# Five of eighty gathered tiles as 352 single rows and 288 copied columns, two bodies in a loop round, and three transpose copies moved to ScalarE

## The chip, the cores and the metric

The kernel runs on one core of a Trainium2 chip. Five engines of the core take part, each with a queue of its own: TensorE (PE in the profile; PEld is its weight load), VectorE (DVE), ScalarE (ACT), GpSimd (POOL) and SyncE (SP). ScalarE and SyncE issue most of the transfers; ACTq and SPq stand for that issuing. The metric is the time of one execution on the device in microseconds, median of several runs.

## The reference

One layer of a graph network over 12,500 nodes and 212,500 edges sorted by their target node, all in float32.

```python
h = jnp.maximum(_layernorm(x, axis=-1), 0.0)                  # 12500 x 64
msg_in = jnp.concatenate([h[src], edge_attr_64], axis=1)       # 212500 x 128
msg = jax.nn.relu(msg_in @ W_pre + b_pre)
z_sum = segment_sum(msg, dst); deg = segment_sum(1, dst)
z = z_sum / jnp.maximum(deg, 1.0)[:, None]
h2 = jax.nn.relu(z @ W_up + b_up) + h
x = x + jnp.where(deg[:, None] > 0, h2, h)
```

For every edge the row `h[src]` has to be fetched: 212,500 rows of 256 bytes in no order.

## The kernel before, in words

**Tiling.** The edges go in 415 chunks of 512 (and a tail of 20). A chunk is four tiles of 128 edges: edge `4p + j` of the chunk stands in partition `p` of tile `j`. The first 15 chunks are written out; the other 400 are 20 bodies of `SC = 20` chunks, `u` from 0 to 19. Body 0 is written out, bodies 1 to 9 are one loop, then comes a block of code for the tail and some tests, and bodies 10 to 19 are a second loop on TensorE and VectorE. On SyncE, ScalarE and GpSimd one loop runs through.

**One chunk.** A ring of ten buffers `comb[k]` (`RING = 10`) takes each chunk: its left 64 columns are `h[src]`, its right 64 the edge's features. TensorE transposes the four tiles into PSUM (`turn`, L655), VectorE copies them to `comb_t` (`evacuate`, L1010), TensorE multiplies with `W_pre` (`multiply`, L661), VectorE takes the maximum with minus the bias into `msg` (`message`, L1016), and TensorE multiplies `msg` with a one-hot matrix of the targets (`sum_window`, L685; the one-hot is VectorE's L1003, the counts are L696). VectorE adds the window to the accumulator `acc` (`add_window`, L1031). TensorE's order is: turn chunk n, count n, sum n-1, multiply n. VectorE's is: evacuate n, one-hot n+1, add window n-1, message n. `comb_t`, `msg` and the PSUM banks have two buffers each. Twice in a body, at `u` = 6 and 16, a block of finished sums is staged and projected (L703, L704), and at `u` = 8 and 18 VectorE finishes it (`finish`, L1056 and after).

**Where the rows of h come from.** GpSimd gathers a tile with one indirect DMA (L495), four in a chunk, once the chunk ten before has been turned. In bodies 1 to 19 four of the eighty tiles of a body take other ways, each the last tile (`j = 3`) of its chunk:

- Chunks `u` = 3, 10 and 17 (`ROW_U`): 128 DMAs of one row each (L310). SyncE issues rows 0 to 55 of each tile, spread over its own work for seven or six chunks; ScalarE issues rows 56 to 127 (`fetch_tile`), in one go, once the chunk ten before has been turned. Row addresses are loaded to registers first, up to 28 at a time (L302).
- Chunk `u` = 18 (`COL_U`): VectorE copies 128 columns one by one out of a transposed copy of h in SBUF (`copy_columns`, L987), eight in each of the chunks 2 to 17, and picks the right half of each (`choose_half`, L995). `multiply_cols` uses them in place of the transposed tile. SyncE loads the table of halves at `u` = 7 (L409).

**What sets SyncE's order.** For each chunk it waits until the chunk ten before has been turned, issues the 128 KB of edge features (L325), then its part of the row DMAs, and at fixed places the loads and stores of the finished blocks. ScalarE does nothing in bodies 1 to 19 but `fetch_tile`; it evacuates the first 15 chunks (L583).

Of the kernel before, what the change touches and what calls it, by code (L numbers as in the profile page):

```python
# [5 lines left out]
def gnn_kernel(nc, x, src, dst, edge, W_pre, b_pre, W_up, b_up, out):  # L6
    f32, i32, bf16 = mybir.dt.float32, mybir.dt.int32, mybir.dt.bfloat16
    ALU, ACT, AX = mybir.AluOpType, mybir.ActivationFunctionType, mybir.AxisListType

    N, D = x.shape  # L10
    E, DE = edge.shape
    F = D + DE
    P = 128
# [24 lines left out]
    MIDDLE = BODIES // 2  # L38
    AT_MIDDLE = FIRST + SC * MIDDLE
    PAIRS = RAW // 2  # L40

# [6 lines left out]
    ROW_SP = 56  # L48
    ROW_LOAD = 28
    ROW_BY_SP, ROW_BY_ACT = 16 * ROW_SP, 16 * (P - ROW_SP)  # L50
# [14 lines left out]

    SP_PARTS = row_parts(0, ROW_SP)
# [5 lines left out]
    COL_U = (18,)  # L72
    COL_AT = (range(2, 18),)
    COL_AHEAD = (7,)
    COL_TILES, COL_LOAD = len(COL_U), 8
    COL_PART = P // len(COL_AT[0])
    assert all(len(at) * COL_PART == P and at[-1] < u for at, u in zip(COL_AT, COL_U))
    assert len({(U + u) % RING for u in ROW_U + COL_U} | {U - 1, RING - 1}) == ROW_TILES + COL_TILES + 2

# [48 lines left out]
    half_table = nc.dram_tensor("half_table", [BODIES, COL_TILES * P], f32)  # L128
# [3 lines left out]
    with ExitStack() as ctx:  # L132
        def sb(name, shape, dt=f32):
            return ctx.enter_context(nc.sbuf_tensor(name, shape, dt))

        def sem(name):
            return ctx.enter_context(nc.semaphore(name))
# [50 lines left out]
        row_src = acc[0:BODIES, 1, ZERO_PAST:ZERO_PAST + (ROW_TILES + COL_TILES) * CHUNK].bitcast(i32).rearrange(  # L188
            "i (r e) -> i r e", r=ROW_TILES + COL_TILES)
# [3 lines left out]
        col, col_h, col_half = ([sb(f"{name}{c}", [P, P]) for c in range(COL_TILES)] for name in ("col", "col_h", "col_half"))  # L193
        w_twice = sb("w_twice", [P, F])

        col_off, own_half = sb("col_off", [BODIES, COL_TILES * P], i32), sb("own_half", [P, 1])
# [25 lines left out]
        src_f, src_p, src_k, src_h = (t[0:BODIES, 0:COL_TILES * P] for t in (  # L222
            more_res[0][:, :, :].rearrange("p s f -> p (s f)"), xh, upd, more_xh[0][:, :, :].rearrange("p s f -> p (s f)")))
# [42 lines left out]
        col_half_in, cols_copied, col_h_made = ([sem(f"{name}{c}") for c in range(COL_TILES)]  # L266
                                                for name in ("col_half_in", "cols_copied", "col_h_made"))
# [48 lines left out]
        def _(sp):  # L316
# [35 lines left out]
            for c, u in enumerate(COL_U):  # L352
                sp.dma_start(row_src[:, ROW_TILES + c, :], body_chunks[:, u, :]).then_inc(row_src_in, 16)
# [50 lines left out]
            def load_halves(i, c):  # L404

                if not isinstance(i, int) or i > 1:
                    sp.wait_ge(col_h_made[c], i - 1)
                    sp.sem_inc(col_loads_begun, 1)
                sp.dma_start(col_half[c][:, :], half_table[bass.ds(i, 1), c * P:(c + 1) * P].broadcast_to([P, P])  # L409
                             ).then_inc(col_half_in[c], 16)  # L410
# [12 lines left out]
            def load_body(i):  # L423
                first = isinstance(i, int) and i == 0
                for t in range(SB):
                    if t % 2 == 0:
                        load_next_idx(SB // 2 * i + t // 2, t // 2)
                    for u in range(t * U, (t + 1) * U):
                        load_next_edges(SC * i + (FIRST + u), (U + u) % RING)
                        rows_part(i, u)  # L430
                        if u in COL_AHEAD and not first:
                            load_halves(i, COL_AHEAD.index(u))
# [12 lines left out]
            sp.dma_start(half_table[:, :], src_h).then_inc(half_table_stored, 16)  # L445
# [3 lines left out]
            with sp.Fori(2, BODIES) as i:  # L449
                load_body(i)  # L450
# [94 lines left out]
        def _(act):  # L545
# [89 lines left out]
        def _(pe):  # L635
# [29 lines left out]
            def multiply_cols(n, k, c, uses):  # L665

                pe.wait_ge(evacuated, n + 1)
                for j in range(J - 1):
                    pe.matmul(ps_m[k % 2][:, j * F:(j + 1) * F], comb_t[k % 2][:, j, :], w_pre[:, :], start=True, stop=True)
                o = ps_m[k % 2][:, ROW_J * F:J * F]  # L670
                pe.matmul(o, comb_t[k % 2][D:F, ROW_J, :], w_pre[D:F, :], start=True, stop=False)
                pe.wait_ge(col_h_made[c], uses)
                pe.matmul(o, col_h[c][:, :], w_twice[:, :], start=False, stop=True).then_inc(multiplied, 1)  # L673
# [56 lines left out]
            def body(i):  # L730
                for u in range(SC):
# [4 lines left out]
                    if less and not first:  # L736

                        tiles = (SC // RING * J - 1) * i + (J * (k // RING + 1) + (0 if u >= less[0] else 1))
                        if u in ROW_U:
                            r = ROW_U.index(u)  # L740
                            pe.wait_ge(rows_by_sp[r], ROW_BY_SP * i)
                            pe.wait_ge(rows_by_act[r], ROW_BY_ACT * i)
# [24 lines left out]
            with pe.Fori(1, MIDDLE) as i:  # L767
                body(i)
# [15 lines left out]
            with pe.Fori(MIDDLE, BODIES) as i:  # L784
                body(i)
# [29 lines left out]
        def _(dve):  # L815
# [125 lines left out]
            dve.wait_ge(row_src_in, 16 * (1 + COL_TILES))  # L941
# [3 lines left out]
            dve.tensor_copy(src_f.rearrange("i (c p) -> i c p", c=COL_TILES), row_src[:, ROW_TILES:, ROW_J::J]  # L945
# [3 lines left out]
            def columns_of_sources():  # L949
# [3 lines left out]
                n, p, k, q = src_f, src_p, src_k, src_h  # L953
# [19 lines left out]
            def load_places(i, u, part):  # L973

                for c, at in enumerate(COL_AT):
                    if u in at:
                        first = COL_PART * (u - at[0]) + COL_LOAD * part
                        places = nc.values_load_multi_w_load_instructions(
                            bass.at_runtime_partition(col_off[0:1, c * P + first:c * P + first + COL_LOAD], i),
                            engines=[mybir.EngineType.DVE], min_val=0, max_val=PAIRS_OF_ROWS * P - 1,  # L980
                            skip_runtime_bounds_check_because="the sources are nodes")[1]
                        return [(c, e, place) for e, place in zip(range(first, first + COL_LOAD), places)]
                return []

            def copy_columns(columns):
                for c, e, place in columns:
                    copied = dve.tensor_copy(col[c][:, e:e + 1], node_cols[:, bass.ds(place, 1)])  # L987
                    if e == P - 1:
                        copied.then_inc(cols_copied[c], 1)

            def choose_half(i, c):
                dve.wait_ge(col_half_in[c], 16 * i)
                dve.sem_inc(halves_begun, 1)
                dve.wait_ge(cols_copied[c], i)
                dve.scalar_tensor_tensor(out=col_h[c][:, :], in0=col_half[c][:, :], scalar=own_half[:, 0:1], in1=col[c][:, :],  # L995
                                         op0=ALU.is_equal, op1=ALU.mult).then_inc(col_h_made[c], 1)
# [85 lines left out]
            def body(i):  # L1082
                with_cols = not isinstance(i, int)
                bases = {}
                one_hot(SC * i + FIRST, FIRST)
                for u in range(SC):
                    n, k = SC * i + (FIRST + u), FIRST + u
                    evacuate(n, k)
# [16 lines left out]
                    for part in range(1, COL_PART // COL_LOAD if with_cols else 0):  # L1105
                        copy_columns(load_places(i, u, part))
# [6 lines left out]
            with dve.Fori(1, MIDDLE) as i:  # L1113
                body(i)
# [35 lines left out]
            with dve.Fori(MIDDLE, BODIES) as i:  # L1150
                body(i)
# [65 lines left out]
```

## Time and profile before

| | before |
|---|---|
| median of 3 runs | 2022.42 us (2018.38 to 2027.19) |
| profiled execution | 2019.84 us |
| its span, first to last instruction | 2018.0 us |
| mean granted TensorE clock | 0.782 of 2.4 GHz |
| PE busy | 1573.1 us (78%) |
| POOL busy | 1503.8 us (75%) |
| DVE busy | 1159.7 us (57%) |
| ACT busy | 65.3 us (3%) |

The page counts no register, branch, wait or DMA-issuing instruction as busy, so ACT's 3% says nothing of its 4104 DMA issues, and SyncE has no share at all. "issue" as a releaser is time in which the engine waited for nothing that the profile shows. In the views of one line, x is the number of executions, followed by the shortest, the median and the longest in ns, and the first and last start in us.

### The profile page before, as it was taken

What the parts mean: (1) busy time and instruction counts of PE and PEld (TensorE: products, weight loads), DVE (VectorE), ACT (ScalarE), POOL (GpSimd) and SP (SyncE); (2) the same over time, 40 slices, a digit from 0 to 9 for tenths busy, and PEclk for the clock granted to TensorE, in tenths of its full rate; (3) what the DMA queues carried; (4) which work ended last, traced back from release to release, by engine and by line L of the source; (5) the groups of instructions that cost most, each with busy time, mean ns of one, the idle gap of its engine ahead of it and who ended that gap; (6) DMA issues with size and microseconds to landing.
All of it is one profiled execution on the core that took longest, in us unless ns stands there. A gap on an engine that the chain in (4) does not pass through costs nothing.

```text
span 2018.0 us, 53064 instructions
## 1 busy us (share of the span) xinstructions
PE 1573.1 (78%) x10747; PEld 1373.3 (68%) x10747; DVE 1159.7 (57%) x4635; ACT 65.3 (3%) x120; POOL 1503.8 (75%) x1593
## 2 busy tenths in 40 slices
PE   1789888888787888878878886868787877768678
PEld 0678777777676777767667675757676766667567
DVE  7456646565555556555557464646474655555556
ACT  6320000000000000000000000000000000000000
POOL 7777777777777777777777777777777777777773
PEclk9799767777777868687778687867786877787788
DMA  6333333323332323332333333232323332323231
GB/s 184 73 65 67 65 61 60 64 60 63 60 63 60 68 58 65 60 64 57 63 60 64 62 63 61 59 64 60 61 62 63 60 64 57 64 60 65 58 68 35
DMA packets 383115, 130.73 MB, mean 65 GB/s; under 512 B 353509, under 2 KB 356227, under 8 KB 382675
## 3 DMA queue, kind: packets, MB, share of 16 engines
q1 hardware_dynamic: 323830, 74.59, 17.5%
q0 software_dynamic: 50720, 52.01, 13.4%
q14 instruction: 340, 2.79, 0.5%
q10 hardware_dynamic: 8208, 1.07, 0.3%
q8 instruction: 17, 0.28, 0.1%
HBM read 121.08 MB, written 6.41 MB: 63 GB/s over the span
## 4 chain that ended last, share of the span: by engine, by line
SPq 62%; issue 18%; PE 11%; DVE 4%; POOL 1%; DMA 1%; ACTq 1%; ACT 1%; DVEq 0%; POOLq 0%
SPq L310 37%; SPq L302 11%; SPq L325 10%; PE bank L685 4%; PE bank L661 4%; POOL comb L495 1%; PE bank L655 1%; ACTq L310 1%; ACT nodes L560 1%; SPq L321 1%; SPq L396 1%; SPq L386 1%; PE bank L696 1%; SPq L387 1%; DMA h_part<-h_table 1%
## 5 line engine op out<-in xcount | busy, mean ns | idle before, releaser
L495 POOL DMA_INDIRECT comb<-h_table,src_idx x1524 | 1443.3, 947 | 466.3 <-issue 453.8
L685 PE MATMUL bank<-onehot,msg 128*128 128x64 f32 x3320 | 568.1, 326 | 23.9 <-DVE msg L1016 6.4
L661 PE MATMUL bank<-w_pre,comb_t 128*128 128x128 f32 x3168 | 561.4, 333 | 4.3 <-ACT comb_t L583 4.3
L685 PEld LDWEIGHTS bank<-onehot,msg 128*128 128x128 f32 x3320 | 504.4, 232 | 68.5 <-DVE msg L1016 42.2
L661 PEld LDWEIGHTS bank<-w_pre,comb_t 128*128 128x128 f32 x3168 | 498.9, 239 | 4.4 <-issue 4.4
L655 PE MATMUL bank<-ident,comb 128*128 128x128 f32 x1660 | 328.1, 333 | 201.8 <-DMA comb<-h_table,src_idx 97.9
L1010 DVE COPY comb_t<-bank 128x512 f32<-128x512 f32 x400 | 274.7, 687 | 298.4 <-PE bank L655 291.2
L1016 DVE TENSOR_TENSOR msg<-bank,b_neg 128x512 f32<-128x512 f32 x415 | 286.3, 690 | 225.0 <-PE bank L661 204.8
L655 PEld LDWEIGHTS bank<-ident,comb 128*128 128x128 f32 x1660 | 247.2, 174 | 225.4 <-issue 193.7
L696 PE MATMUL bank<-onehot,ones_half 128*1 128x64 bf16 x1660 | 129.1, 205 | 147.5 <-DVE onehot L1003 93.4
L696 PEld LDWEIGHTS bank<-onehot,ones_half 128*1 128x1 bf16 x1660 | 67.6, 86 | 245.5 <-issue 221.4
L1003 DVE TENSOR_TENSOR onehot<-bank,rel_cols 128x256 f32<-128x256 f32 x415 | 175.2, 422 | 101.9 <-issue 84.4
L987 DVE COPY col<-nodes 128x1 f32 x2432 | 221.2, 147 | 5.7 <-issue 4.7
L1031 DVE TENSOR_TENSOR acc<-acc,bank 128x128 f32 x415 | 119.5, 288 | 133.6 <-PE bank L685 122.5
L704 PE MATMUL bank<-b_last,sums 1*75 1x65 f32 x320 | 61.6, 277 | 0.0
L703 PE MATMUL bank<-w_up,sums 128*75 128x65 f32 x320 | 60.4, 276 | 0.1
L1056 DVE TENSOR_TENSOR xh<-x_part,h_part 75x256 f32<-75x256 f32 x40 | 16.8, 419 | 68.4 <-DMA h_part<-h_table 68.4
L495 POOL DMA_INDIRECT comb<-in_x_dram,first_idx x40 | 39.6, 990 | 13.8 <-issue 11.9
L703 PEld LDWEIGHTS bank<-w_up,sums 128*75 128x75 f32 x320 | 40.1, 166 | 11.2 <-DVE sums L1052 1.2
L704 PEld LDWEIGHTS bank<-b_last,sums 1*75 1x75 f32 x320 | 37.5, 159 | 12.9
L673 PE MATMUL bank<-w_twice,col_h 128*128 128x128 f32 x38 | 12.8, 433 | 42.7 <-DVE col_h L995 42.7
L673 PEld LDWEIGHTS bank<-w_twice,col_h 128*128 128x128 f32 x38 | 8.0, 261 | 46.7 <-DVE col_h L995 46.5
(134 smaller groups left out, 313.3 us busy)
## 6 DMA issues: line engine op xcount, KB each, us to landing
comb<-h_table ACTq DMA_DIRECT2D x4104, 0.2 KB
comb<-in_edge_attr_dram SPq DMA_DIRECT2D x415, 128.0 KB
comb<-h_table SPq DMA_DIRECT2D x3192, 0.2 KB
comb<-h_table,src_idx POOLq DMA_INDIRECT x1524
x_part<-in_x_dram SPq DMA_DIRECT2D x40, 75.0 KB
h_part<-h_table SPq DMA_DIRECT2D x40, 75.0 KB
out_dram<-res SPq DMA_DIRECT2D x40, 75.0 KB
nodes<-in_x_dram SPq DMA_DIRECT2D x3, 768.0 KB, 10.1
```

Of the source, the lines that this page charges most:

```text
L302: offsets = nc.values_load_multi_w_load_instructions(bass.at_runtime_partition(row_off[0:1, r, first:past], i), engines=[kind], min_val=0, ...
L310: eng.dma_start(comb[slot][p:p + 1, ROW_J, 0:D].bitcast(mybir.dt.uint8), h_bytes[bass.ds(offsets[p], D * 4)].rearrange("(a b) -> a b", a=1 ...
L325: sp.dma_start(comb[k][:, :, D:F], edge_chunks[bass.ds(n, 1), :, :, :].rearrange("c p j f -> (c p) j f")).then_inc(edge_in[k], 16)
L495: pool.indirect_dma_start(out=comb[k][:, j, 0:D], out_offset=None, in_=table[:, :], in_offset=bass.IndirectOffsetOnAxis(ap=index[:, j:j + ...
L655: last = pe.transpose(ps_t[k % 2][:, j * P:(j + 1) * P], comb[k][:, j, :], ident[:, :])
L661: last = pe.matmul(ps_m[k % 2][:, j * F:(j + 1) * F], comb_t[k % 2][:, j, :], w_pre[:, :], start=True, stop=True)
L685: last = pe.matmul(ps_w[k % 2][:, 0:WIN], msg[k % 2][:, j, :], onehot[k % U][:, j, :], start=(j == 0), stop=(j == J - 1))
L696: pe.matmul(ps_w[k % 2][0:1, WIN:2 * WIN], ones_half[:, :], upper[:, j, 1::2], start=(j == 0), stop=(j == J - 1))
L987: copied = dve.tensor_copy(col[c][:, e:e + 1], node_cols[:, bass.ds(place, 1)])
L1003: dve.tensor_tensor(onehot[k % U][:, :, :], ps_iota.unsqueeze(1).broadcast_to([P, J, WIN]), rel.unsqueeze(2).broadcast_to([P, J, WIN]), AL ...
L1010: dve.tensor_copy(comb_t[k % 2][:, :, :], ps_t[k % 2][:, :].rearrange("p (j e) -> p j e", j=J)).then_inc(evacuated, 1)
L1016: dve.tensor_tensor(msg[k % 2][:, :, :], ps_m[k % 2][:, :].rearrange("p (j f) -> p j f", j=J), b_neg[:, :].unsqueeze(1).broadcast_to([P, J ...
```

## The change

The tiles that GpSimd does not gather become five in eighty, so that it issues 75 indirect DMAs in a body where it issued 76.

- **Rows.** The last tiles of chunks 3 and 10 are rows as before; of chunk 17 only the rows 0 to 95 are (`MIXED = 96`). SyncE issues 48 of each tile (it was 56), ScalarE 80, 80 and 48 (it was 72 each): 352 rows in a body in place of 384.
- **Columns.** VectorE copies 288 columns in a body in place of 128: the last 32 of chunk 17's tile, and all of chunks 11 and 18. They are spread as sixteen in each of the chunks 0 to 17, eight where they stood before and eight behind `message`. The halves are one table of 288 columns, loaded at `u` = 12. `choose_half` runs at 11, 17 and 18.
- **Transposes.** The copy of the transposed chunk to `comb_t` moves from VectorE to ScalarE for the chunks `u` = 13, 0 and 7 (`ACT_EVAC`). Those are the chunks whose turning ScalarE waits for anyway before it may issue the next tile's rows into their buffer; the copy stands ahead of those rows.
- **Loops.** SyncE, ScalarE, TensorE and VectorE go through two bodies in a round. The block between the two loops now stands behind body 10, and body 11 is written out.

```diff
+    MIDDLE = BODIES // 2 + 1
...
-    ROW_SP = 56
+    ROW_SP = 48
+    MIXED = 96
+    ROW_PAST = (P, P, MIXED)
...
+    ACT_EVAC = tuple((u - RING) % SC for u in ROW_U)
...
-    COL_U = (18,)
-    COL_AT = (range(2, 18),)
-    COL_AHEAD = (7,)
+    COL_U = (ROW_U[-1], 11, 18)
+    COL_FIRST = (MIXED, 0, 0)
+    COL_SIZE = [P - first for first in COL_FIRST]
+    for c, chunks in enumerate(((15, 16), range(0, 8), (*range(8, 15), 17))):
+        for q in range(COL_SIZE[c] // COL_LOAD):
+            COL_PARTS[chunks[q // 2]].append((c, COL_FIRST[c] + COL_LOAD * q))
+    HALF_AHEAD = 12
...
+            def evacuate(n, k):
+                act.wait_ge(multiplied, n - 1)
+                act.sem_inc(act_rows_begun, 1)
+                act.activation(comb_t[k % 2][:, :, :], ps_t[k % 2][:, :].rearrange("p (j e) -> p j e", j=J), ACT.Copy
+                               ).then_inc(evacuated, 1)
+
             def fetch_tile(i, r):
-                act.wait_ge(turned, SC * i + (FIRST + ROW_U[r] - RING + 1))
+                n = SC * i + (FIRST + ROW_U[r] - RING)
+                act.wait_ge(turned, n + 1)
                 act.sem_inc(act_rows_begun, 1)
-                for first in range(ROW_SP, P, ROW_LOAD):
-                    past = min(first + ROW_LOAD, P)
+                if ROW_U[r] >= RING or not isinstance(i, int):
+                    evacuate(n, FIRST + ROW_U[r] - RING)
+                for first in range(ROW_SP, ROW_PAST[r], ROW_LOAD):
+                    past = min(first + ROW_LOAD, ROW_PAST[r])
...
-            with act.Fori(1, BODIES) as i:
+            for r in range(ROW_TILES):
+                fetch_tile(1, r)
+            with act.Fori(1, BODIES // 2) as i:
                 for r in range(ROW_TILES):
-                    fetch_tile(i, r)
+                    fetch_tile(2 * i, r)
+                for r in range(ROW_TILES):
+                    fetch_tile(2 * i + 1, r)
...
-                    evacuate(n, k)
+                    if not with_cols or u not in ACT_EVAC:
+                        evacuate(n, k)
...
                     message(n, k)
-                    for part in range(1, COL_PART // COL_LOAD if with_cols else 0):
+                    for part in range(1, len(COL_PARTS[u]) if with_cols else 0):
                         copy_columns(load_places(i, u, part))
```

ScalarE's queue in the loop, one row tile of the kernel before (`fetch_tile`, the loop's last):

```order
L604 REGISTER_ALU
L302 REGISTER_ALU
L302 TENSOR_LOAD row_off
L310 DMA comb<-h_table 1x256 x28
L302 REGISTER_ALU
L302 TENSOR_LOAD row_off
L310 DMA comb<-h_table 1x256 x28
L302 REGISTER_ALU
L302 TENSOR_LOAD row_off
L310 DMA comb<-h_table 1x256 x16
```

and the last two row tiles of the loop in the changed kernel:

```order
L622 ACTIVATE comb_t<-bank 128x512
L319 REGISTER_ALU
L319 TENSOR_LOAD row_off
L327 DMA comb<-h_table 1x256 x28
L319 REGISTER_ALU
L319 TENSOR_LOAD row_off
L327 DMA comb<-h_table 1x256 x28
L319 REGISTER_ALU
L319 TENSOR_LOAD row_off
L327 DMA comb<-h_table 1x256 x24
L628 REGISTER_ALU
L620 REGISTER_ALU
```

A tile of 80 rows has three loads of addresses, one of 48 rows has two, and the copy of the transposes stands ahead of each: a chunk's multiplication now waits behind all rows of the tile before.

VectorE's queue from one message to the next copy of the transposes, before:

```order
L1016 TENSOR_TENSOR msg<-bank,b_neg 128x512
L1008 REGISTER_ALU
L1010 COPY comb_t<-bank 128x512
L978 REGISTER_ALU
L978 TENSOR_LOAD col_off
L1003 ISA
L1003 TENSOR_TENSOR onehot<-bank,rel_cols 128x256
```

and in the changed kernel, in a chunk with sixteen columns:

```order
L1061 TENSOR_TENSOR msg<-bank,b_neg 128x512
L1022 REGISTER_ALU
L1022 TENSOR_LOAD col_off
L1031 ISA
L1031 COPY col<-nodes 128x1
...
L1031 COPY col<-nodes 128x1
L1053 REGISTER_ALU
L1055 COPY comb_t<-bank 128x512
L1022 REGISTER_ALU
L1022 TENSOR_LOAD col_off
L1048 ISA
L1048 TENSOR_TENSOR onehot<-bank,rel_cols 128x256
```

A load of eight places and eight copies of a column have come between the message and the next chunk's copy.

## Rows read from the trace of the kernel before

**Rows 1.** The page: the chain that ended last, by line.

```profile
SPq L310 37%; SPq L302 11%; SPq L325 10%; PE bank L685 4%; PE bank L661 4%; POOL comb L495 1%; PE bank L655 1%; ACTq L310 1%; ACT nodes L560 1%; SPq L321 1%; SPq L396 1%; SPq L386 1%; PE bank L696 1%; SPq L387 1%; DMA h_part<-h_table 1%
```

**Rows 2.** Waits of GpSimd: waiter and releaser, us in total, times, longest.

```profile
POOL comb L495 <- issue: 471.1, 1540, 1.6
POOL comb L495 <- PE bank L655: 11.3, 37, 0.3
```

**Rows 3.** The gather's line, L495.

```profile
L495 POOL DMA_INDIRECT comb<-h_table,src_idx x1524: 940/944/1242, 84.6 to 1991.6; - x191
```

**Rows 4.** SyncE's loop line, L449, and its waits from 279.6 to 1041 us.

```profile
L449 SPq ALU_OP  x18: 37/37/37, 340.6 to 1986.4; - x18
```

```profile
SPq L408 <- DVE col_h L995: 3.6, 1, 3.6
```

**Rows 5.** Waits of all engines, 1251.5 to 1929.9 us (seven bodies).

```profile
PE bank L655 <- DMA comb<-h_table: 69.3, 17, 9.0
```

**Rows 6.** Timeline of SyncE, one part of a row tile: start, us, what, count.

```profile
1705.71 2.73 SPq L310 DMA_DIRECT2D comb<-h_table  x8
```

**Rows 7.** Loads of row addresses, L302, 279.6 to 1041 us.

```profile
L302 ACTq TENSOR_LOAD <-row_off x73: 1235/1912/2177, 281.3 to 1034.3; - x73
L302 SPq TENSOR_LOAD <-row_off x63: 899/1802/2079, 291.0 to 1035.8; - x63
```

**Rows 8.** ScalarE: one row tile in the timeline, its evacuations (L583).

```profile
1640.80 27.70 ACTq L310 DMA_DIRECT2D comb<-h_table  x72
```

```profile
L583 ACT ACTIVATE comb_t<-bank x15: 571/597/598, 51.9 to 114.0; 128x512 f32<-128x512 f32 x15
```

**Rows 9.** Timeline of one chunk on VectorE at full clock.

```profile
1014.71 0.68 DVE L1010 COPY comb_t<-bank 128x512 f32<-128x512 f32 x1
...
1015.71 0.73 DVE L987 COPY col<-nodes 128x1 f32 x8
...
1016.93 0.69 DVE L1016 TENSOR_TENSOR msg<-bank,b_neg 128x512 f32<-128x512 f32 x1 [0.16 <-PE bank L661]
1017.54 0.68 DVE L1010 COPY comb_t<-bank 128x512 f32<-128x512 f32 x1
```

**Rows 10.** Loads of column places, L978, 279.6 to 1041 us.

```profile
L978 DVEq TENSOR_LOAD <-col_off x128: 592/599/784, 303.0 to 1039.4; - x128
```

**Rows 11.** Timeline of one chunk at half clock.

```profile
1005.50 1.06 PE L655 MATMUL bank<-ident,comb 128*128 128x128 f32 x4 [3.54 <-DMA comb<-h_table]
...
1010.37 1.06 PE L655 MATMUL bank<-ident,comb 128*128 128x128 f32 x4
1010.61 0.69 DVE L1016 TENSOR_TENSOR msg<-bank,b_neg 128x512 f32<-128x512 f32 x1 [1.32 <-PE bank L661]
1011.65 1.32 PEld L685 LDWEIGHTS bank<-onehot,msg 128*128 128x128 f32 x8
```

**Rows 12.** Waits of all engines, 279.6 to 1041 us (eight bodies).

```profile
DVE comb_t L1010 <- PE bank L655: 131.6, 96, 5.0
...
DVE msg L1016 <- PE bank L661: 83.9, 95, 1.4
...
PE bank L655 <- DMA comb<-h_table,src_idx: 80.5, 53, 3.6
```

**Rows 13.** Stretches: us, PE, PEld, DVE, ACT, POOL busy, PEclk, DMA share, GB/s.

```profile
279.60:1041.00 761.40, 626.38 (x4111) 544.11 (x4111) 437.87 (x1767) 0.00 (x0) 575.96 (x608) 0.77 0.31 62
```

```profile
1074.00:1101.00 27.00, 24.39 (x215) 21.43 (x215) 22.44 (x96) 0.00 (x0) 20.38 (x22) 1.00 0.32 67
```

**Rows 14.** Timeline: VectorE at the head of a loop round.

```profile
387.88 0.42 DVE L1003 TENSOR_TENSOR onehot<-bank,rel_cols 128x256 f32<-128x256 f32 x1 [2.43 <-issue]
```

**Rows 15.** The gather's group in body 0 (84 to 184.6), then 279.6 to 1041.

```profile
L495 POOL DMA_INDIRECT comb<-h_table,src_idx x80 | 75.7, 946 | 25.7 <-issue 24.5 <-PE bank L655 1.2
```

```profile
L495 POOL DMA_INDIRECT comb<-h_table,src_idx x608 | 576.0, 947 | 185.5 <-issue 180.9 <-PE bank L655 4.6
```

**Rows 16.** Timeline of the end: the last chunk's transposes.

```profile
2006.69 0.60 PE L655 MATMUL bank<-ident,comb 128*128 128x128 f32 x4
```

More of the change, by code:

```diff
@@ L64, in row_parts @@
         return parts
+    ACT_EVAC = tuple((u - RING) % SC for u in ROW_U)
     SP_PARTS = row_parts(0, ROW_SP)
     assert len(SP_PARTS) == SC and all((U + u) % RING not in (U - 1, RING - 1) for u in ROW_U)
-    COL_U = (18,)
-    COL_AT = (range(2, 18),)
-    COL_AHEAD = (7,)
[L75 to L78, printed above, removed]
+    COL_U = (ROW_U[-1], 11, 18)
+    COL_LOAD = 8
+    COL_FIRST = (MIXED, 0, 0)
+    COL_SIZE = [P - first for first in COL_FIRST]
+    COL_TILES, COL_ALL = len(COL_U), sum(COL_SIZE)
+    COL_PARTS = {u: [] for u in range(SC)}
+    for c, chunks in enumerate(((15, 16), range(0, 8), (*range(8, 15), 17))):
+        for q in range(COL_SIZE[c] // COL_LOAD):
+            COL_PARTS[chunks[q // 2]].append((c, COL_FIRST[c] + COL_LOAD * q))
+        assert chunks[-1] < COL_U[c] and len(chunks) * 2 * COL_LOAD == COL_SIZE[c]
+    HALF_AHEAD = 12
+    assert len({(U + u) % RING for u in ROW_U + COL_U} | {U - 1, RING - 1}) == ROW_TILES + COL_TILES - 1 + 2
     NK = N // P
@@ L220, in gnn_kernel @@
             [sb(f"more_{name}{e}", [MP, s, D]) for e, s in enumerate(MORE)] for name in ("x", "h", "xh", "res"))
-        src_f, src_p, src_k, src_h = (t[0:BODIES, 0:COL_TILES * P] for t in (
-            more_res[0][:, :, :].rearrange("p s f -> p (s f)"), xh, upd, more_xh[0][:, :, :].rearrange("p s f -> p (s f)")))
+        src_h = sb("src_h", [BODIES, COL_ALL])
+        src_f = sums[0:BODIES, :, :].rearrange("i c n -> i (c n)")[:, 0:COL_ALL]
+        src_p = stats[0:BODIES, :, :].rearrange("i k s -> i (k s)")[:, 0:COL_ALL]
+        src_k = col_off[:, :].bitcast(f32)
         deg_max = sb("deg_max", [NP, FS])
@@ L430, in load_body @@
                         rows_part(i, u)
-                        if u in COL_AHEAD and not first:
-                            load_halves(i, COL_AHEAD.index(u))
+                        if u == HALF_AHEAD and not first:
+                            load_halves(i)
                     if t == 0 and first:
@@ L448, in _ @@
             load_body(1)
-            with sp.Fori(2, BODIES) as i:
-                load_body(i)
+            with sp.Fori(1, BODIES // 2) as i:
+                load_body(2 * i)
+                load_body(2 * i + 1)
             for u in range(ROW_U[0]):
@@ L766, in _ @@
             pe.wait_ge(w_twice_made, 2)
-            with pe.Fori(1, MIDDLE) as i:
-                body(i)
+            with pe.Fori(0, (MIDDLE - 1) // 2) as i:
+                body(2 * i + 1)
+                body(2 * i + 2)
             pe.wait_ge(out_cols, 1)
@@ L783, in _ @@
             pe.wait_ge(tail_added, 2)
-            with pe.Fori(MIDDLE, BODIES) as i:
-                body(i)
+            body(MIDDLE)
+            with pe.Fori((MIDDLE + 1) // 2, BODIES // 2) as i:
+                body(2 * i)
+                body(2 * i + 1)
             pe.wait_ge(added, CHUNKS - LAST)
@@ L973, in load_places @@
             def load_places(i, u, part):
[L975 to L983, printed above, removed]
+                if part >= len(COL_PARTS[u]):
+                    return []
+                c, first = COL_PARTS[u][part]
+                at = sum(COL_SIZE[:c]) + first - COL_FIRST[c]
+                places = nc.values_load_multi_w_load_instructions(
+                    bass.at_runtime_partition(col_off[0:1, at:at + COL_LOAD], i),
+                    engines=[mybir.EngineType.DVE], min_val=0, max_val=PAIRS_OF_ROWS * P - 1,
+                    skip_runtime_bounds_check_because="the sources are nodes")[1]
+                return [(c, e, place) for e, place in zip(range(first, first + COL_LOAD), places)]
             def copy_columns(columns):
                 for c, e, place in columns:
-                    copied = dve.tensor_copy(col[c][:, e:e + 1], node_cols[:, bass.ds(place, 1)])
+                    at = e - COL_FIRST[c]
+                    copied = dve.tensor_copy(col[c][:, at:at + 1], node_cols[:, bass.ds(place, 1)])
                     if e == P - 1:
@@ L1082, in body @@
             def body(i):
-                with_cols = not isinstance(i, int)
+                with_cols = not (isinstance(i, int) and i == 0)
                 bases = {}
@@ L1112, in _ @@
             dve.wait_ge(nodes_swapped, TURNS)
-            with dve.Fori(1, MIDDLE) as i:
-                body(i)
+            with dve.Fori(0, (MIDDLE - 1) // 2) as i:
+                body(2 * i + 1)
+                body(2 * i + 2)
             dve.wait_ge(tail_in, 16 * 4)
@@ L1149, in _ @@
             dve.wait_ge(tail_added, 2)
-            with dve.Fori(MIDDLE, BODIES) as i:
-                body(i)
+            body(MIDDLE)
+            with dve.Fori((MIDDLE + 1) // 2, BODIES // 2) as i:
+                body(2 * i)
+                body(2 * i + 1)
             add_window(CHUNKS - 1, CHUNKS - 1, *load_bases(CHUNKS - 1, 1))
```

57 lines of the change are left out of this document (33 added, 24 removed).

## The prediction, made before the changed kernel had run

> **What bounds the kernel now.** I read the chain of waits first, then the waits of GpSimd and SyncE, then single chunks in the timeline. The busy shares don't help: TensorE leads with 78%, yet no line of its own has more than 4% of the chain, which is SyncE's issuing to 58% [rows 1].
>
> GpSimd never stands still. Its gathers are 0.30 us apart by its own issuing, and TensorE held it up for 11.3 us in the whole run [rows 2]. From the first gather of h at 84.6 us to the last at 1991.6 us there are 1523 steps, 1.252 us each [rows 3]: a body of 76 gathers takes 95.2 us.
>
> SyncE never stands still either. Seventeen rounds of its loop take 1986.4 - 340.6 = 1645.8 us, 96.8 us each, and in eight bodies it waited 3.6 us [rows 4]. That is longer than GpSimd's 95.2 us: it starts far ahead (up to ten chunks, the ring), loses 1.6 us in each body, and from the middle on TensorE waits for its rows, 69.3 us in seven bodies [rows 5]. The ring lets GpSimd run on, so the cost shows at the end: the last gather starts at 1991.6 us, the last chunk is turned only at 2006.7 us [rows 3, 16], and 11.3 us of closing work follow to 2018.0.
>
> So two limits lie beside each other: GpSimd's 95.2 us a body, and a backlog of TensorE, some 15 us at the end, that SyncE makes.
>
> **What the change takes away.**
> - GpSimd: one gather in each of 19 bodies, 19 x 1.252 = 23.8 us. Nothing covers it, since nothing else holds GpSimd.
> - SyncE: 24 row DMAs fewer in a body. Eight take 2.73 us [rows 6], 0.34 each: 8.2 us. Its loads of addresses become six of 24 (1.80 us, the median) where two of eight (0.90), four of 24 and two of 28 (2.08) stood [rows 7]: 13.2 - 10.8 = 2.4 us. One loop jump in two bodies: VectorE's costs 2.43 us [rows 14], so 1.2 us. Together 96.8 - 11.8 = 85.0 us a body. The larger table of halves is one DMA, as before, and has nine chunks until it is used.
>
> **What it adds.**
> - ScalarE. 72 rows with two of their loads take 27.70 us [rows 8]; less 1.91 and 1.24 for the loads (the median and the shortest) [rows 7] that is 0.34 a row. A tile of 80 rows: 27.3, two loads of 1.91, one of 1.8, some 0.5 of register work: 33.4 us. The tile of 48: 16.3 + 1.9 + 1.5 + 0.5 = 20.2 us. With half a jump that is 88 us a body; GpSimd's new pace is 75 x 1.252 = 93.9, so it fits. The three copies are 0.60 us each [rows 8]; the sequencer need not wait for them, so they cost between 0 and 1.8 us, and I take 0.5. What counts is their place. Seven chunks at GpSimd's new pace are 32.9 us, a tile of 80 is 33.4, so the second and the third copy may come 0.5 and 1 us late; behind the tile of 48, ScalarE has 28.2 us for 20.2 and is on time again. TensorE's multiplication waits behind it, and VectorE's message behind that.
> - VectorE. Eight more columns take 0.73 us [rows 9], their load of places 0.60 us [rows 10]. Ahead of the one-hot the load runs beside the copy of the transposes; behind the message it runs beside the message (0.69 us) but is issued only after it, and the columns wait for it. Between 0.73 (load hidden) and 1.4 us (nothing hidden) I take 1.1. A body: 18 x 1.1 = 19.8, two first parts more 1.5, two more choices of halves some 0.6, less three copies of 0.68 (2.0) and half a jump (1.2): 18.7 us. In the first eight bodies VectorE waits for TensorE's transposes and products alone 131.6 + 83.9 = 215.5 us [rows 12], 26.9 a body. That leaves 26.9 - 18.7 - 1.3 (shorter body) = 7 us.
> - A chunk at full clock takes 1017.54 - 1014.71 = 2.83 us now [rows 9], VectorE busy through but for 0.16. It becomes 2.67 + 1.1 = 3.8 us, VectorE's. At half clock it takes 1010.37 - 1005.50 = 4.87 us [rows 11], TensorE's. There the message ends at 1011.30, and the sums that begin at 1011.65 at half clock take some 2 us, longer than 1.1 + 0.68 for columns and copy: the second part is hidden.
> - TensorE. Products of columns now at three chunks in a body, a tile in two pieces at one of them: some 0.3 us each, 1 us.
>
> **Do TensorE and VectorE together still keep up?** The clock is 0.77 on the mean [rows 13], so 46% of the time at half: some 9 of 20 chunks slow, 11 at full clock. Eleven get 1.0 us longer: 11 us, plus 1 for the columns, less 1.2 for the jump. TensorE waits 80.5 / 8 = 10.1 us a body for gathered tiles [rows 12], and the new body is 1.25 us shorter. At this mixture it comes out 2 us short. But slow chunks follow upon idling: once TensorE has a backlog (1074 to 1101 us) its clock is 1.00 [rows 13], and a chunk is then 3.8 us against a pace of 4.7. So a backlog of a few chunks arises after loop jumps, finished blocks and the block in the middle, and is worked off. The ring has room for it, as the 15 us of now show, in which GpSimd lost nothing.
>
> **Columns beside gathers.** Body 0 copies no column: its gathers take 946 ns; later, with 128 a body, 947 [rows 15]. That is 0.1 us a body; for 288 copies I add 0.1 us, 2 us in all (0 to 4).
> By the Trainium skill ("SBUF — State Buffer", in "SBUF: two separate sides") a float32 copy on VectorE from SBUF to SBUF locks GpSimd out of their shared port, and it cannot write its descriptors; this would speak against the change. By that rule the trace should show the lock in the gather's duration, and it shows 1 ns.
>
> **The sum**, on the profiled span of 2018.0 us: gathers -23.8; columns beside gathers +2; end backlog, now 2006.7 - 1991.6 = 15.1 us, to 8 (it can't be under the 2.5 us of landing, and stays at 15 if nothing is caught up, so -12 to 0): -7. That makes 1989.2 us of span, 1991.0 with the 1.84 us outside it. The median of the runs lies 2.58 us above the profiled one: 1993.6, rounded 1994 us, 1.4% less than before.
>
> **The rivals.**
> - *A, the order on ScalarE takes GpSimd's place.* Where TensorE and VectorE need 29 us for the six chunks after the tile of 48, nothing is caught up and each body is 33.4 + 33.4 + 29 = 95.8 us. For it: both sides are within 1 to 3 us of the pace, and each late copy idles TensorE and costs clock. Against: a backlog raises the clock. Then 84.6 + 80 x 1.252 + 19 x 95.8 + 14 of end = 2019 us of span, about as before; half way, at 95, 2004.
> - *B, VectorE's columns make it slower.* The same chain, its place behind the message in 18 chunks: if the added part costs 1.4 us and VectorE's gaps let TensorE's clock fall to about 0.65, more chunks go at 4.87. With 14 of 20 slow, 14 x 4.87 + 6 x 4.1 = 92.8, and 5 us for projections, blocks and jumps make 98: 2061 us of span. It decides from 95.8 us a body on. For it: VectorE's margin of 7 us is the smallest of all. Against: at half clock TensorE is never idle, which brings the clock back.
> - *C, SyncE stays the bound.* It would have to lose 9 us a body to something unseen; 2005 to 2018 us.
> - *D, the lock on the port.* If each of the 160 more copies held GpSimd up for its 0.73 / 8 = 0.09 us [rows 9], 14.6 us a body: 84.6 + 100.2 + 19 x 108.5 + 14 = 2260 us. Rows 15 speak against it. This is the Trainium skill's rule above as a mechanism of this kernel.
>
> **How the numbers follow.** Forecast 0.60, A 0.20, B 0.11, C 0.04, D 0.01, something else 0.04. Within 0.5% (10 us) is about what a measurement here can't tell from no change. Faster than that: the forecast, half of A, most of C and of the rest, 0.75. Same: the other half of A, 0.13. Slower: B, D and a part of the rest, 0.12. The forecast's own range is 1986 to 2001 us; to leave out no more than 2 in 10, the range reaches into A, to 2015.
>
> **What would show it.** Right: GpSimd's gathers still 1.25 us apart and not held up by TensorE; SyncE's loop round of two bodies waiting again for turned chunks; no long waits of TensorE for rows; a chunk at full clock of 3.8 us with VectorE closed; the last turn within 10 us of the last gather. Wrong: TensorE waiting for ScalarE's copies by more than 2 us each, GpSimd waiting for turned chunks, a clock under 0.7, or a second column part far over 1.1 us.

## The result and the profile after

The changed kernel took 2064.7 us (median of 4), the kernel before 2020.4: a ratio of 1.0191, 95% interval 1.0168 to 1.0214. It is 1.9% slower where 1.4% faster was forecast. Measured again in another job it had 1.0255 (1.0218 to 1.0293). The profile shown below is from that second measurement, with a span of 2078.7 us. The two ratios differ by more than either interval allows, so that for this kernel differences between jobs under about 1% mean little. Kernels are compared below by their ratios to the kernel before in the same job; 1% is 20 us. Executions over 1.5% slower than the fastest of the same kernel are left out of the ratios but not out of the medians, and the profiles of the first measurement and of act_72 are of such slow ones.

| | before | changed |
|---|---|---|
| profiled span | 2018.0 us | 2078.7 us |
| PE busy | 78% | 81% |
| DVE busy | 57% | 72% |
| POOL busy | 75% | 72% |
| mean granted clock | 0.782 | 0.786 |
| last gather starts | 1991.6 us | 2023.7 us |
| from there to the end | 26.4 us | 55.0 us |

The chain that ended last, by line, of the changed kernel (to compare with [rows 1]):

```profile
PE 36%; DVE 18%; ACTq 17%; issue 15%; DVEq 12%; ACT 1%; DMA 0%; SPq 0%
ACTq L327 13%; PE bank L695 12%; PE bank L724 10%; DVEq L1022 9%; DVE col L1031 8%; PE bank L689 4%; ACTq L319 4%; DVE comb_t L1055 2%; PE bank L703 2%; PE bank L743 2%; PE bank L742 2%; PE bank L712 2%; PE bank L735 2%; DVE msg L1061 1%; DVE onehot L1048 1%
```

SyncE, 62% before (58% in three of its lines [rows 1]), has left it altogether. TensorE, VectorE (the loads of column places, L1022, and the columns, L1031) and ScalarE's row issuing stand there now.

The gather's line of the changed kernel, and waits of its engines (waiter and releaser, us in total, times, longest), to compare with [rows 2, 3]:

```profile
L512 POOL DMA_INDIRECT comb<-h_table,src_idx x1505: 938/944/1191, 84.1 to 2023.7; - x189
```

```profile
PE bank L695 <- DVE comb_t L1055: 101.2, 180, 1.1
...
POOL comb L512 <- PE bank L689: 55.1, 101, 11.4
...
PE bank L695 <- ACT comb_t L622: 30.1, 12, 16.4
```

The median gather is 944 ns as before, but there are 1939.6 us between the first and the last of 1505, 1.290 us each, not 1.252: TensorE held GpSimd up for 55.1 us, single waits up to 11.4. Another 28.2 us, in ten waits, GpSimd waited for the tables of indices, which SyncE loads in its turn. A wait that was not there before is 101.2 us of TensorE in front of its multiplication, for VectorE's copy of the transposes, and 30.1 us for ScalarE's.

SyncE's loop line and its waits for turned chunks (to compare with [rows 4]):

```profile
L465 SPq ALU_OP  x9: 33/33/41, 455.4 to 2017.7; - x9
```

```profile
SPq L342 <- PE bank L689: 350.3, 189, 14.2
```

SyncE is relieved indeed: it waits 350 us for turned chunks, 193.8 of them from 460 to 1900 us, where in the kernel before one wait of 0.8 us stands in that stretch. So its round now shows TensorE's pace: eight rounds of two bodies in 1562.3 us, 97.6 us a body. GpSimd could do one in 93.9. For some bodies the ring takes up the difference; then it is full, and GpSimd waits. The full ring is also what has to be worked off behind the last gather: the last chunk is turned at 2062.3 us, 38.6 after the last gather starts, 15.1 before [rows 16].

### The profile page after: what moved, and what is told of

Read it like the earlier page. It is cut to its first block, busy times and chain, and to the rows that moved or that the text cites. A ratio compares the mean times of both kernels' runs of the same rounds, so it can differ in the third digit from the quotient of the medians.

```text
span 2085.8 us, 58658 instructions
## 1 busy us (share of the span) xinstructions
PE 1707.8 (82%) x10861; PEld 1453.5 (70%) x10861; DVE 1490.1 (71%) x7657; ACT 99.3 (5%) x177; POOL 1485.9 (71%) x1574
## 4 chain that ended last, share of the span: by engine, by line
PE 40%; DVE 17%; ACTq 16%; issue 14%; DVEq 12%; ACT 1%; DMA 0%; SPq 0%
PE bank L695 12%; ACTq L327 12%; PE bank L724 11%; DVEq L1022 9%; DVE col L1031 8%; PE bank L689 5%; ACTq L319 3%; PE bank L703 2%; DVE comb_t L1055 2%; PE bank L743 2%; PE bank L735 2%; PE bank L742 2%; PE bank L712 2%; DVE msg L1061 1%; PE bank L710 1%
## 5 line engine op out<-in xcount | busy, mean ns | idle before, releaser
L512 POOL DMA_INDIRECT comb<-h_table,src_idx x1505 | 1425.7, 947 | 516.7 <-issue 437.5
L695 PE MATMUL bank<-w_pre,comb_t 128*128 128x128 f32 x2864 | 526.5, 341 | 137.7 <-DVE comb_t L1055 103.6
L724 PE MATMUL bank<-onehot,msg 128*128 128x64 f32 x3320 | 581.2, 331 | 39.6 <-DVE msg L1061 31.4
L1031 DVE COPY col<-nodes 128x1 f32 x5472 | 577.8, 151 | 41.4 <-issue 22.2
L724 PEld LDWEIGHTS bank<-onehot,msg 128*128 128x128 f32 x3320 | 517.8, 238 | 86.2 <-DVE msg L1061 56.2
L695 PEld LDWEIGHTS bank<-w_pre,comb_t 128*128 128x128 f32 x2864 | 453.5, 240 | 167.4 <-DVE comb_t L1055 129.9
L689 PEld LDWEIGHTS bank<-ident,comb 128*128 128x128 f32 x1660 | 265.3, 182 | 33.9 <-issue 19.3
L1055 DVE COPY comb_t<-bank 128x512 f32<-128x512 f32 x343 | 237.2, 692 | 42.5 <-PE bank L689 35.5
L622 ACT ACTIVATE comb_t<-bank 128x512 f32<-128x512 f32 x57 | 34.0, 597 | 1830.5 <-PE bank L689 1440.7
L703 PE MATMUL bank<-w_pre,comb_t 128*128 128x128 f32 x342 | 75.5, 379 | 9.5 <-DVE comb_t L1055 9.3
L703 PEld LDWEIGHTS bank<-w_pre,comb_t 128*128 128x128 f32 x342 | 64.4, 274 | 12.2 <-DVE comb_t L1055 11.9
L742 PEld LDWEIGHTS bank<-w_up,sums 128*75 128x75 f32 x320 | 38.6, 162 | 17.9 <-DVE sums L1097 7.9
L712 PE MATMUL bank<-w_twice,col_h 128*128 128x128 f32 (+1 forms) x114 | 37.5, 426 | 13.2 <-DVE col_h L1040 13.2
```

The source lines that it names most:

```text
L512: pool.indirect_dma_start(out=comb[k][:, j, 0:D], out_offset=None, in_=table[:, :], in_offset=bass.IndirectOffsetOnAxis(ap=index[:, j:j + ...
L689: last = pe.transpose(ps_t[k % 2][:, j * P:(j + 1) * P], comb[k][:, j, :], ident[:, :])
L695: last = pe.matmul(ps_m[k % 2][:, j * F:(j + 1) * F], comb_t[k % 2][:, j, :], w_pre[:, :], start=True, stop=True)
L724: last = pe.matmul(ps_w[k % 2][:, 0:WIN], msg[k % 2][:, j, :], onehot[k % U][:, j, :], start=(j == 0), stop=(j == J - 1))
L1031: copied = dve.tensor_copy(col[c][:, at:at + 1], node_cols[:, bass.ds(place, 1)])
L1055: dve.tensor_copy(comb_t[k % 2][:, :, :], ps_t[k % 2][:, :].rearrange("p (j e) -> p j e", j=J)).then_inc(evacuated, 1)
```

## The experiments

Each run was timed beside the kernel before, on the same chip. The runs went in three jobs on three chips: again, no_second_part, filler and dve_evac in the first, act_72, filler_dve, two_bodies and four_tiles_dve in the second, ten_parts and five_256 in the third.

**The changed kernel again.** No edit.

> The changed kernel itself once more, for a profile beside the others. Every theory expects 1.5 to 2.3% more than before (2050 to 2070 us). Theory T (the second part of the columns makes a full-clock chunk 3.8 to 4.2 us, TensorE is idle for a quarter of it, its clock does not stay up, and a body of TensorE and VectorE takes 97 to 99 us): GpSimd held up by TensorE for tens of us, from about body 5 on, and TensorE waiting for VectorE's copies (L1055) about 100 us. Rival R1 (ScalarE's late copies): TensorE waiting for ScalarE's copies (L622) by more than 40 us.

1.0255 (1.0218 to 1.0293), 2076.0 us. The waits are those above: GpSimd 55.1 us on TensorE, TensorE 101.2 us on VectorE's copies, as theory T expects, and 30.1 us on ScalarE's, under the 40 that R1 asked for.

**Without the second part.**

```diff
                     message(n, k)
-                    for part in range(1, len(COL_PARTS[u]) if with_cols else 0):
-                        copy_columns(load_places(i, u, part))
```

The kernel leaves 144 of the 288 columns at zero.

> The changed kernel without the loads and copies behind the message: 144 of the 288 columns are not copied and stand at zero, all else as it is. Theory T: a full-clock chunk is 2.8 us again, GpSimd's 75 gathers are the bound: 1985 to 2000 us, 1 to 1.7% under before. Rival R1 (it is ScalarE's copies behind its rows): stays above 2030 us, since ScalarE's queue is the same. Rival R3 (the larger table of halves, the products of columns or the two-body rounds cost it): stays above 2040 us.

0.9843 (0.9810 to 0.9877), 1991.9 us. That is where my forecast stood, so everything but the second parts is worth about what I had put down for it. R3 falls, and R1 as a cause that acts without the second parts. ScalarE's copies are late here too, and more so:

```profile
PE bank L695 <- ACT comb_t L622: 89.6, 16, 15.7
...
POOL comb L512 <- PE bank L689: 13.4, 44, 0.3
```

These are waits of the kernel without the second part. 89.6 us of TensorE waiting for ScalarE cost nothing that shows at the end: GpSimd's longest wait for TensorE is 0.3 us.

**Filler products for the clock.**

```diff
+            def fill(n, k):
+                upper = onehot[k % U][:, :, :].bitcast(bf16)
+                for j in range(8):
+                    pe.matmul(ps_w[k % 2][0:1, 2 * WIN:3 * WIN], ones_half[:, :], upper[:, j % J, 1::2], start=True, stop=True)
...
                     sum_window(n - 1, k - 1)
+                    if not first:
+                        fill(n, k)
```

> The changed kernel with eight more small products of one weight column (bf16, 64 columns each, into an unused part of the counts' bank) ahead of every multiply in the bodies 1 to 19, where TensorE waits for the copy of the transposes. About 0.55 us of TensorE a chunk at full clock, 0.75 at half. Theory T with the clock as the lever: TensorE's idle time in full-clock chunks is filled, the granted clock rises from 0.79 to 0.9 or more, and the time falls by 20 to 50 us to 2010 to 2040. Rival R2 (only VectorE's length counts, the clock is a by-product): the time stays within 10 us of the changed kernel or grows by up to 40 us, since at half clock the products are TensorE's own time.

The clock rose as expected, from 0.786 to 0.881; the time was 2055.2 us, 1.0184 (1.0138 to 1.0231), under the changed kernel of the same job (1.0255) by 21 us in the medians and 14 in the ratios, whose intervals just overlap. That is the lower edge of theory T's range of gains or below it, and just outside R2's 10 us, so it decides between them barely if at all. The products are TensorE's own time, so the run can't say what the clock alone would have given. What it says: in this kernel the granted clock was raised without getting the loss back.

**All copies of the transposes on VectorE.**

```diff
-    ACT_EVAC = tuple((u - RING) % SC for u in ROW_U)
+    ACT_EVAC = ()
...
-                if ROW_U[r] >= RING or not isinstance(i, int):
-                    evacuate(n, FIRST + ROW_U[r] - RING)
```

> The changed kernel with all copies of transposes on VectorE, none on ScalarE. Theory T: VectorE gets 3 x 0.69 = 2 us a body more, but TensorE no longer waits for ScalarE in body 1 (13 us once): 0 to +30 us against the changed kernel, 2060 to 2090. Rival R1 (ScalarE's copies stand behind its rows and hold up the chain): falls by 20 us or more, under 2040.

2037.9 us, 1.0053 (1.0018 to 1.0087). I had expected no gain; R1 won here, though its other forecast, that no_second_part would stay slow, had failed: the late copies cost time only beside the second parts. Giving VectorE 2 us more a body made the kernel 2.0% faster, 41 us. Part of it is one event, at the head of body 1 in the timeline of the changed kernel:

```profile
190.88 0.65 PE L689 MATMUL bank<-ident,comb 128*128 128x128 f32 x4 [1.68 <-DMA comb<-h_table,src_idx]
208.54 0.60 ACT L622 ACTIVATE comb_t<-bank 128x512 f32<-128x512 f32 x1 [32.78 <-issue]
...
209.19 2.08 PE L695 MATMUL bank<-w_pre,comb_t 128*128 128x128 f32 x8 [16.41 <-ACT comb_t L622]
```

Chunk 0 is turned at 191.5 us, and ScalarE copies it at 208.5, when it has issued all 80 rows of body 1's first tile: TensorE idles for 16.4 us. The other eleven waits on L622 add 13.7 us. With the copies on VectorE the loop line of SyncE shows 96.0 us a body:

```profile
L465 SPq ALU_OP  x9: 33/33/41, 438.2 to 1974.3; - x9
```

Beside the changed kernel's line this parts the gain in two: at the first of these points the changed kernel is 455.4 - 438.2 = 17 us behind, and the sixteen bodies after it add 26 us, 1.6 us each.

**ScalarE copies, but behind 72 rows.**

```diff
-    ROW_SP = 48
+    ROW_SP = 56
```

> The changed kernel with SyncE issuing 56 rows of each tile and ScalarE 72, 72 and 40 (48, and 80, 80 and 48 in the changed one); ScalarE still copies three chunks' transposes. Moving those copies back to VectorE gave 38 us, though it adds 2 us of VectorE to a body. Theory L (the copies come late, behind 80 rows): a tile of 72 takes 30 us against 34 for seven chunks, the copy is never late but in body 1; the time falls by 15 to 35 us to 2040 to 2060, and TensorE's waits for L622 after body 1 go to nearly none. Rival (the copies cost by something else than lateness): within 8 us of the changed kernel. SyncE has 95 to 96 us of work in a body then and does not bind at 97.

2043.2 us, 1.0078 (1.0053 to 1.0104), which is what theory L expected. The waits of TensorE for ScalarE's copies in this kernel:

```profile
PE bank L695 <- ACT comb_t L622: 14.9, 1, 14.9
```

One wait is left, that of body 1, and the time is nearly that with all copies on VectorE (1.0053). So what counts is mostly not who copies but behind how many rows. The account is not closed, though: 15 us of visible waits went (30.1 to 14.9), and 1.8% of time, 36 us, measured across two jobs. Some of the rest may lie in slow stretches behind a wait, which was not shown, and SyncE's share of the rows moved with the edit. What the wait of body 1 costs by itself is open too, since this kernel keeps it.

**Both, filler products and copies on VectorE.** The edits of the two runs together.

> The small products ahead of every multiply and all copies of transposes on VectorE. The clock's 21 us and the 38 us of the copies, if they are independent of each other: 2076 - 21 - 38 = 2017 us, about as before, clock 0.88 or more. If both act on the same thing (TensorE idling behind a late copy, and the slow stretch after it): 2030 to 2040.

2030.4 us, 1.0039 (1.0007 to 1.0071), clock 0.879; the kernel with only the copies moved has 1.0053 (1.0018 to 1.0087). The gains do not add up to the 2017 of independent causes. With all copies on VectorE the filler products give nothing that can be measured; that they acted on the same idle time as the late copies is my reading.

**The kernel before with two bodies in a round.**

```diff
-            with sp.Fori(2, BODIES) as i:
-                load_body(i)
+            with sp.Fori(1, BODIES // 2) as i:
+                load_body(2 * i)
+                load_body(2 * i + 1)
```

and the same on ScalarE, TensorE and VectorE.

> The kernel before with two bodies in a loop round and the middle block behind body 10, nothing else of the change. SyncE saves half a jump, 1.2 us of its 96.8 a body: if SyncE's queue makes the backlog at the end, the backlog falls from 15 us by up to 10 (it can't fall under GpSimd's pace): 2008 to 2016 us. Rival (the longer loop costs instruction fetches): 2020 or more.

2012.5 us, 0.9952 (0.9931 to 0.9973). SyncE's round fell from 96.8 to 95.4 us a body. The last gather starts at 1993.1 us (1991.6 before), and the end comes 18.4 us later, not 26.4; TensorE waits for rows in this kernel

```profile
PE bank L660 <- DMA comb<-h_table: 3.7, 2, 2.7
```

where it waited 69.3 us in seven bodies alone [rows 5]. The edit takes half a jump a body off four queues. In the kernel before, TensorE's wait of 6.02 us for rows that ends at 1716.58 us ends 2.8 us after SyncE has issued the last twelve rows of a part (1709.34 to 1713.82 us). So it is SyncE's queue that made the backlog, as far as this one wait and its round of 96.8 us go; no run took the jump off SyncE alone.

**Four tiles, with the smaller share of rows.** 352 rows, 160 columns, copies on VectorE.

```diff
-    COL_U = (ROW_U[-1], 11, 18)
+    COL_U = (ROW_U[-1], 18)
-    COL_FIRST = (MIXED, 0, 0)
+    COL_FIRST = (MIXED, 0)
...
```

The rest of the edit spreads the columns over the chunks and takes the copies off ScalarE, as above.

> The changed kernel without the fifth tile: 352 rows and 160 columns (32 of chunk 17, 128 of chunk 18), 8 a chunk and 16 in chunks 15 and 16, all transposes copied by VectorE. GpSimd 95.2 us a body as before, SyncE 85. If the part of my reasoning on the backlog holds, TensorE stays close to GpSimd: 2005 to 2013 us, 0.5 to 0.8% under before, TensorE waiting for rows under 20 us in all. Rival (the pair of TensorE and VectorE needs 95 us even with 8 columns): 2018 or more.

2011.4 us, 0.9949 (0.9926 to 0.9972), as expected. Eight columns a chunk are no burden. GpSimd still has its 76 gathers. From 460 to 1900 us, 15.2 bodies of 94.8 us, SyncE waits 154.0 us for turned chunks. That is 10.1 us a body, which leaves 84.7 us of SyncE's own, where my sum had 85.0. But the time is that of two_bodies (0.9952): beyond the half jump SyncE's relief gave nothing that can be measured, and the last chunk is turned at 2000.0 us, 10.1 after the last gather starts at 1989.9, though SyncE had slack.

**Ten second parts in place of eighteen.** Copies on VectorE; the kernel leaves 64 of the 288 columns at zero.

```diff
-                    for part in range(1, len(COL_PARTS[u]) if with_cols else 0):
+                    for part in range(1, len(COL_PARTS[u]) if with_cols and (u % 2 == 0 or u in (7, 17)) and u != 0 else 0):
```

> The version with all copies of transposes on VectorE, with the second eight columns in ten chunks of a body (2, 4, 6, 7, 8, 10, 12, 14, 16, 17) in place of eighteen; 64 of the 288 columns are not copied and stand at zero. If the chain of TensorE and VectorE sets the time and each second part costs it about 0.5 us on the mean over both clock levels, the body falls from 96 to GpSimd's 93.9 us already here and the backlog with it: 1990 to 2005 us. If the price lies in the last few parts only as a step (the clock), it lies above 2015.

1993.5 us, 0.9863 (0.9842 to 0.9883), no more than without any second part (0.9843). Its SyncE loop shows GpSimd's pace, 93.8 us a body:

```profile
L465 SPq ALU_OP  x9: 33/33/41, 432.8 to 1934.3; - x9
```

Against all copies on VectorE with eighteen parts (1.0053, 96.0 us a body), the eight parts taken out are worth 1.9%, 38 us, or 2.2 us a body; the ten left cost nothing that can be measured. So there is a threshold between ten and eighteen parts, where the pair of TensorE and VectorE comes under GpSimd's pace.

**Five tiles with 256 columns.** A whole kernel: three row tiles as before (SyncE 56 rows, ScalarE 72 of each), two tiles of columns with fourteen second parts, copies on VectorE.

```diff
-    ROW_SP = 48
-    MIXED = 96
+    ROW_SP = 56
+    MIXED = P
...
-    COL_U = (ROW_U[-1], 11, 18)
-    COL_FIRST = (MIXED, 0, 0)
+    COL_U = (11, 18)
+    COL_FIRST = (0, 0)
...
+    for c in range(2):
+        for q in range(16):
+            COL_PARTS[9 * c + 9 * q // 16].append((c, COL_LOAD * q))
```

> A whole kernel with five tiles of eighty: three as rows as before (SyncE 56, ScalarE 72 of each), two as 256 columns with the second eight in fourteen chunks, all transposes copied by VectorE, two bodies in a round. Four second parts fewer and one product of columns fewer than dve_evac: the chain of TensorE and VectorE 94 us, SyncE 95.6 us with half a jump, GpSimd 93.9. So SyncE and the chain bind together: 2005 to 2020 us, no better than two_bodies' 2012. Rival (the chain alone counts): 1995 to 2005.

1996.2 us, 0.9883 (0.9854 to 0.9912): the best whole kernel here, 1.2% under the kernel before, and in the range of the rival (the chain alone counts), not in mine. Its gather line and SyncE's loop:

```profile
L511 POOL DMA_INDIRECT comb<-h_table,src_idx x1505: 940/944/1237, 84.0 to 1968.7; - x189
```

```profile
L464 SPq ALU_OP  x9: 33/33/33, 431.4 to 1950.1; - x9
```

The last gather starts 22.9 us earlier than before, which is the fifth tile's 23.8; TensorE held GpSimd up for 10.1 us, 11.3 before; the last chunk is turned at 1979.2 us, 10.5 after the last gather starts. Those are two terms of my sum, the gathers and the backlog (8 us), in a kernel in which the chain of TensorE and VectorE stays out of the way. The third is not there: SyncE's round is 94.9 us a body, and from 460 to 1900 us it waited for a turned chunk once, 0.8 us. With 56 rows of each tile it is again the engine that never waits, 1 us a body over GpSimd's 93.9.

## Why the prediction was wrong, point by point

- *What bounds the kernel now: right.* GpSimd at 95.2 us a body, and a backlog that SyncE makes. Two_bodies took 8 us of the end away with nothing but half a jump a body.
- *GpSimd, -23.8 us: right as a term*, seen in five_256 (22.9). In the changed kernel it was eaten, since GpSimd was no longer what set the pace.
- *SyncE from 96.8 to 85 us: right,* 84.7 in four_tiles_dve. The time that it bought was no more than that of half a jump alone.
- *The second part of the columns, 1.1 us: right.* A chunk near full clock in the changed kernel:

```profile
315.54 0.68 DVE L1061 TENSOR_TENSOR msg<-bank,b_neg 128x512 f32<-128x512 f32 x1
316.19 0.96 DVE L1031 COPY col<-nodes 128x1 f32 x8
...
317.17 0.69 DVE L1055 COPY comb_t<-bank 128x512 f32<-128x512 f32 x1
...
317.92 1.16 PE L695 MATMUL bank<-w_pre,comb_t 128*128 128x128 f32 x8 [0.54 <-DVE comb_t L1055]
...
319.79 0.68 DVE L1061 TENSOR_TENSOR msg<-bank,b_neg 128x512 f32<-128x512 f32 x1
```

  From message to copy it is 317.17 - 315.54 = 1.63 us, 0.61 before [rows 9]: 1.02 more. The load of places is hidden beside the message. From one message to the next this chunk takes 4.25 us, not 3.8; before its one-hot VectorE sat 0.60 us while it loaded the window's addresses as well, and this, every third or fourth chunk, I had left out. It is not the whole excess: a later chunk at full clock without it took 4.14 us, from the message at 1011.71 to that at 1015.85 us.
- *Do TensorE and VectorE keep up: this is the step that failed.* I had worked out that at the clock of now the pair would be 2 us a body too slow, and set that aside because a backlog raises the clock: in 1074 to 1101 us it was 1.00 [rows 13]. But there TensorE was busy for 24.39 of 27.00 us, because VectorE had time. In the changed kernel, near full clock and in a long stretch with a backlog:

```profile
315.00:323.00 8.00, 5.56 (x45) 4.61 (x44) 6.83 (x38) 0.00 (x0) 6.10 (x7) 0.96 0.36 76
1000.00:1900.00 900.00, 753.19 (x4793) 637.44 (x4794) 666.94 (x3518) 16.12 (x27) 648.98 (x685) 0.78 0.31 62
```

  TensorE is busy 5.56 of 8 us, since each multiplication waits for VectorE, and over 900 us the clock is 0.78, no higher than before. That there was a backlog all the while shows in TensorE's waits for gathered rows, 1.7 us in the whole run (97.9 before). So the 20 chunks of a body, with projections and blocks, took 4.9 us each on the mean (97.6 / 20), above the pace of 4.7, where I had counted on 3.8 at full clock. A clock read where TensorE was the bound was carried to a state where it would wait for VectorE in every chunk. The number that I set aside, 2 us a body over 93.9, is what dve_evac measured (96.0), in part by luck, as its terms were off. What a higher clock alone would have given stays open, as the filler's own time stands against it.
- *The margin of 7 us on VectorE* was made of its waits. They are waits for TensorE's results in a chain that goes back and forth between the two. VectorE's waits in the whole run, before and in the changed kernel:

```profile
DVE comb_t L1010 <- PE bank L655: 291.2, 199, 11.5
DVE msg L1016 <- PE bank L661: 204.8, 237, 6.9
```

```profile
DVE comb_t L1055 <- PE bank L689: 36.5, 48, 2.6
DVE msg L1061 <- PE bank L695: 157.3, 143, 18.0
```

  Those for transposes were used up, but those for products stayed: 218.7 us with 61.4 for products of columns, 220.2 before with 15.4 for them. The pair needs 96.0 us even with no copy on ScalarE; at 93.9 there was no margin.
- *ScalarE's copies, 0.5 to 1 us late and caught up: right in size, wrong in what follows.* The copy at `u` = 7 came late in eleven bodies, and TensorE waited for it 13.7 us in all, 1.2 each. That it would be caught up without cost was wrong, and body 1's copy came 16 us late, because at its beginning ScalarE has just been given body 1's first 80 rows; I had looked at the steady state alone. The lateness and the pair's length make up the loss between them. From the changed kernel (1.0255) to dve_evac (1.0053), the copies in their place, it is 2.0%, 41 us; from there to ten_parts (0.9863), eight second parts fewer, it is 1.9%, 38 us.
- *The rivals.* B has the time (2061 us of span, from a body of 98) and the place, the columns behind the message; but the clock did not fall to 0.65, so its 98 is in part luck, and A's late copies were half of the loss. I gave B 0.11 and A 0.20. The two aren't exclusive, as I had treated them: both lengthen the one chain.
- *D, the lock on the port.* The median gather is 944 ns with 288 columns a body as with 128, and the mean 948 where it was 947. By the Trainium skill ("SBUF — State Buffer", "SBUF: two separate sides") GpSimd cannot write its descriptors while such a copy holds the port. These gathers do not show it beside copies of one column, and no run here has longer ones.

In sum: 93.9 us a body forecast, 97.6 measured. Of the 3.7 us, 1.6 go with the late copies (96.0 without them) and 2.2 with eight of the second parts (93.8). 3.7 x 19 = 70 us is most of the 89 that lie between the forecast span of 1989 and 2078.7; the wait of 16 us in body 1 may be the rest.

## What to carry to other kernels

Idle time of an engine inside a chain that passes from engine to engine in every step is no reserve: add the new work to the chain step by step at both clock levels, and ask that the sum stay under the pace of the engine that should bind. Here ten second parts cost nothing that could be measured, and the eight above them 2.2 us in every body.

A queue that issues a long run of transfers is a poor place for an operation that others wait for, even if that operation starts from the same event; look also at the first round, in which the queue begins late.

Where one queue is never seen to wait, a small relief of it can be tried by itself first: two bodies in a round alone gave 0.5%.

## What the runs showed of the hardware

- Eight bf16 products of one weight column ahead of each multiplication lifted the mean granted clock of the changed kernel from 0.786 to 0.881, and the time fell by 0.7% (ratios 1.0255 and 1.0184).
- VectorE's eight single-column copies take 0.73 us behind a one-hot and 0.96 us behind a message. That behind the load nothing is queued ahead and their register instructions set the pace is my reading; no run tested it.
- ScalarE's copy of 128 x 512 from PSUM took 597 or 598 ns in every one of 57 executions, with a queue full of row transfers around it.
